# Attention and feed-forward stage of a fused kernel: norm turns by plain and fp8 matmuls, tokens turned mid-turn, first moments taken earlier

### What is the reference?

```python
x = _L0_conv_ref(x, W1, ln_bias, W2, b2, res_scale)  # x: (16, 32, 32, 48); 18 layers of a quaternary switch unit
t = _to_tokens(x)                                     # (16, 1024, 48)
t = t + _L1_attn_ref(_ln_t(t), Wqkv, bqkv, Wff, bff)  # 6 heads, attention without softmax
t = t + _L1_ffn_ref(_ln_t(t), W1, b1, W2, b2)         # q_mul rounds to fp8 (e5m2), q_acc to fp16
...
def _ln_t(v, eps=1e-05):
    m = jnp.mean(v, axis=-1, keepdims=True)
    s = jnp.var(v, axis=-1, keepdims=True)
    return (v - m) / jnp.sqrt(s + eps)
...
def _qlinear(x, W, b):
    y = q_acc(jnp.einsum('bsk,nk->bsn', q_mul(x), q_mul(W)))
    return q_acc(y + q_mul(b))
```

### What was edited?

The first norm is turned (tokens on partitions to channels on partitions) by plain fp32 matmuls against the identity instead of transpose instructions. The second norm is written as fp8 and turned by plain fp8 matmuls against an fp8 identity. The tokens of the next sample are turned by transpose instructions instead of plain fp32 matmuls, and this now happens in the middle of the turn before, with ScalarE's copy of them moved likewise. VectorE takes the first norm's moments ahead of the second's, and the first sample's moments already between the last steps of the convolution. GpSimd computes the first norm's inverse roots ahead of the second norm's work. `keep_warm` has 4 matmuls for 12 at the start of turn 1, and 1 for 3 behind the second norm's turn in turns 1 to 3.

```diff
         low_g(end, -1, 2)
+        meanwhile(dve)
         leave_b(end, -1)
...
-    norm = sb("norm", [P, 2, 2, SPOTS, PAD])
+    norm = sb("norm", [P, 2, SPOTS, PAD])
+
+    norm_8, eye_8 = sb("norm_8", [P, 2, SPOTS, PAD], F8), sb("eye_8", [P, P], F8)
...
         for t in turns():
+            if t.has(NORM_1):
+                inverse_root(t.i - NORM_1, t.slot(NORM_1), 0)
             if t.has(NORM_2):
                 s, k = t.i - NORM_2, t.slot(NORM_2)
                 pool.wait_ge(V["moments"][1], SPOTS // 2 * (s + 1))
                 nc.gpsimd.tensor_tensor(centred[:, k, 1, :, :], normed(s),
                                         moments[:, k, 1, :, 1].unsqueeze(2).to_broadcast([P, SPOTS, CH]), ALU.subtract).then_inc(V["centred"][1], 1)
                 inverse_root(s, k, 1)
-            if t.has(NORM_1):
-                inverse_root(t.i - NORM_1, t.slot(NORM_1), 0)
             if t.has(NORM_2):
                 s, k = t.i - NORM_2, t.slot(NORM_2)
                 pool.wait_ge(V["centred"][1], s + 1)
                 pool.wait_ge(V["rstd"][1], s + 1)
-                nc.gpsimd.tensor_tensor(norm[:, k, 1, :, 0:CH], centred[:, k, 1, :, :],
-                                        rstd[:, k, 1, :].unsqueeze(2).to_broadcast([P, SPOTS, CH]), ALU.mult).then_inc(V["norm"][1], 1)
+                nc.gpsimd.tensor_tensor(norm_8[:, k, :, 0:CH], centred[:, k, 1, :, :],
+                                        rstd[:, k, 1, :].unsqueeze(2).to_broadcast([P, SPOTS, CH]), ALU.mult, saturate=False).then_inc(V["norm"][1], 1)
...
+        def take_in(s):
+
+            act.wait_ge(S["tz"], s + 1)
+            if s == 0:
+
+                act.wait_ge(S["turned_w"], 1)
+            if s >= KEPT:
+                act.wait_ge(S["o"], s - KEPT + 1)
+            nc.scalar.copy(normed(s), turned[:, 0:SPOTS * CH].rearrange("p (j c) -> p j c", c=CH)).then_inc(S["tok"], 1)
...
         for t in turns():
-            if t.has(NORM_1):
-
-                act.wait_ge(S["tz"], t.i + 1)
-                if t.i == 0:
-
-                    act.wait_ge(S["turned_w"], 1)
-                if t.i >= KEPT:
-                    act.wait_ge(S["o"], t.i - KEPT + 1)
-                nc.scalar.copy(normed(t.i), turned[:, 0:SPOTS * CH].rearrange("p (j c) -> p j c", c=CH)).then_inc(S["tok"], 1)
             if t.i == 0:
+                take_in(0)
                 first_weights()
+                nc.scalar.copy(eye_8[:, :], eye, saturate=False).then_inc(S["eye_8"], 1)
                 other_weights()
+                take_in(1)
...
                 nc.scalar.copy(spread_v[:, k, :, :], small[0:AUG, 64:64 + HEADS * CH].rearrange("p (h n) -> p h n", h=HEADS)).then_inc(S["spread_v"], 1)
+            if 0 < t.i < BATCH - 1:
+                take_in(t.i + 1)
             if t.has(EXPAND):
                 s, k = t.i - EXPAND, t.slot(EXPAND)
 
-                after(act, S["xt_ps"], s + 1, S["zeroed"], 5)
+                after(act, S["xt_ps"], s + 1, S["zeroed"], 6)
                 nc.scalar.copy(x_q[:, k, :], norm_ps[:, :], saturate=False).then_inc(S["x_q"], 1)
...
+    def moments_first(dve):
+
+        dve.wait_ge(S["tok"], 1)
+        take_moments(0, 0, 0)
+        variance(dve, 0, 0, 0)
+        centre(0, 0, 0)
+
     def vector(dve):
...
             if t.has(REDUCE):
                 add_bias(t.i - REDUCE, t.slot(REDUCE), 1)
+            if t.has(NORM_1) and t.i > 0:
+                dve.wait_ge(S["tok"], t.i + 1)
+                take_moments(t.i, t.slot(0), 0)
+                variance(dve, t.i, t.slot(0), 0)
             if t.has(NORM_2):
                 dve.wait_ge(S["t2"], t.i - NORM_2 + 1)
                 take_moments(t.i - NORM_2, t.slot(NORM_2), 1)
-                variance(t.i - NORM_2, t.slot(NORM_2), 1)
+                variance(dve, t.i - NORM_2, t.slot(NORM_2), 1)
             if t.has(REDUCE):
                 quantise(t.i - REDUCE, t.slot(REDUCE), 1)
-            if t.has(NORM_1):
-                dve.wait_ge(S["tok"], t.i + 1)
-                take_moments(t.i, t.slot(0), 0)
-                variance(t.i, t.slot(0), 0)
+            if t.has(NORM_1) and t.i > 0:
+                centre(t.i, t.slot(0), 0)
             if t.has(ATTEND):
                 s, k = t.i - ATTEND, t.slot(ATTEND)
                 if s == 0:
@@ -940,8 +959,6 @@
                 dve.wait_ge(S["g_ps"], s + 1)
                 for odd in range(2):
                     nc.vector.tensor_tensor(g[odd * PAD:odd * PAD + AUG, k, :], small[0:AUG, 384:384 + CH], g_bias[:, :], ALU.add).then_inc(S["g"], 1)
-            if t.has(NORM_1):
-                centre(t.i, t.slot(0), 0)
             if t.i == 0:
                 biases()
...
-                nc.vector.tensor_tensor(norm[:, k, 0, :, 0:CH], centred[:, k, 0, :, :],
+                nc.vector.tensor_tensor(norm[:, k, :, 0:CH], centred[:, k, 0, :, :],
                                         rstd[:, k, 0, :].unsqueeze(2).to_broadcast([P, SPOTS, CH]), ALU.mult).then_inc(V["norm"][0], 1)
...
     def turn_in(pe, s):
         a, b = sample(xa, s), sample(xb, s)
         for c in range(2):
-            nc.tensor.matmul(turned[:, c * U4:c * U4 + P], a[:, c, :], eye[:, :], start=True, stop=True)
-            done = nc.tensor.matmul(turned[:, c * U4 + P:(c + 1) * U4], b[:, c, :], eye[0:PB, 0:PB], start=True, stop=True)
+            nc.tensor.transpose(turned[:, c * U4:c * U4 + P], a[:, c, :], eye[:, :])
+            done = nc.tensor.transpose(turned[:, c * U4 + P:(c + 1) * U4], b[:, c, :], eye[0:PB, 0:PB])
         done.then_inc(S["tz"], 1)
...
+        def turn_next(t):
+
+            s = t.i + 1
+            pe.wait_ge(S["tok"], s)
+            pe.wait_ge(conv["evac_a"], STEPS - GROUPS + s // 2 + 1)
+            pe.wait_ge(conv["evac_b"], STEPS - GROUPS + s // 2 + 1)
+            turn_in(pe, s)
+
         last_weights()
         for t in turns():
-            if t.has(0) and t.i > 0:
-                s = t.i
-                pe.wait_ge(S["tok"], s)
-                if s == 1:
-                    pe.wait_ge(S["w_done"], 1)
-                pe.wait_ge(conv["evac_a"], STEPS - GROUPS + s // 2 + 1)
-                pe.wait_ge(conv["evac_b"], STEPS - GROUPS + s // 2 + 1)
-                turn_in(pe, s)
+            if t.i == 0:
+                pe.wait_ge(S["w_done"], 1)
+                turn_next(t)
             if t.i == 1:
 
                 pe.wait_ge(S["w_done"], 5)
                 pe.wait_ge(conv["evac_a"], STEPS)
-                keep_warm(y_ps[:, :], 12)
+                keep_warm(y_ps[:, :], 4)
             if t.i == BATCH:
 
                 pe.wait_ge(S["tok"], BATCH)
@@ -1045,7 +1065,7 @@
 
                     pe.wait_ge(S["g"], 2 * s)
                 for j in range(SPOTS):
-                    done = nc.tensor.matmul(small[0:AUG, 0:AUG], norm[:, k, 0, j, 0:AUG], norm[:, k, 0, j, 0:AUG], start=j == 0, stop=j == SPOTS - 1)
+                    done = nc.tensor.matmul(small[0:AUG, 0:AUG], norm[:, k, j, 0:AUG], norm[:, k, j, 0:AUG], start=j == 0, stop=j == SPOTS - 1)
                 done.then_inc(S["gram_ps"], 1)
                 if t.since(ATTEND, EXPAND - ATTEND + 1):
 
@@ -1054,8 +1074,8 @@
 
                     pe.wait_ge(S["norm_t"], s)
                 for j in range(0, SPOTS, 2):
-                    done = nc.tensor.transpose(norm_ps[:, j * PAD:(j + 2) * PAD],
-                                               norm[:, k, 0, j:j + 2, :].rearrange("p j c -> p (j c)"), eye[:, :])
+                    done = nc.tensor.matmul(norm_ps[:, j * PAD:(j + 2) * PAD],
+                                            norm[:, k, j:j + 2, :].rearrange("p j c -> p (j c)"), eye[:, :], start=True, stop=True)
                 done.then_inc(S["nt_ps"], 1)
             if t.has(ATTEND):
                 s, k = t.i - ATTEND, t.slot(ATTEND)
@@ -1064,8 +1084,11 @@
                 after(pe, S["gram"], s + 1, S["w_done"], 5)
                 nc.tensor.matmul(small[0:AUG, 64:64 + HEADS * CH], gram[:, k, :], value[:, :, :].rearrange("p h n -> p (h n)"),
                                  start=True, stop=True).then_inc(S["y_mm"], 1)
+            if 0 < t.i < BATCH - 1:
+                turn_next(t)
             if t.has(EXPAND):
                 s, k = t.i - EXPAND, t.slot(EXPAND)
+                pe.wait_ge(S["eye_8"], 1)
                 pe.wait_ge(V["norm"][1], s + 1)
                 if t.has(ATTEND):
 
@@ -1074,14 +1097,14 @@
 
                     pe.wait_ge(S["x_q"], s)
                 for j in range(0, SPOTS, 2):
-                    done = nc.tensor.transpose(norm_ps[:, j * PAD:(j + 2) * PAD],
-                                               norm[:, k, 1, j:j + 2, :].rearrange("p j c -> p (j c)"), eye[:, :])
+                    done = nc.tensor.matmul(norm_ps[:, j * PAD:(j + 2) * PAD],
+                                            norm_8[:, k, j:j + 2, :].rearrange("p j c -> p (j c)"), eye_8[:, :], start=True, stop=True)
                 done.then_inc(S["xt_ps"], 1)
             if t.has(ATTEND):
```

(37 more changed lines are left out.)

### Where does the old version spend its time?

One profiled execution on the slowest core, in us unless ns is written; L12 is line 12 of the kernel. 1 busy time (PEld: TensorE's weight loads), 2 busy tenths in 40 slices (PEclk: granted clock), 3 DMA queues, 4 the chain that ended last, 5 costly groups with the idle time before them and its releaser, 6 DMA issues. The chain is left out here.

```text
span 1262.3 us, 18664 instructions
## 1 busy us (share of the span) xinstructions
PE 1216.1 (96%) x5855; PEld 959.5 (76%) x5855; DVE 1015.5 (80%) x2106; ACT 933.2 (74%) x1877; POOL 925.4 (73%) x919
## 2 busy tenths in 40 slices
PE   3699999999999999999999999999999999999996
PEld 3577888888888877888888888888887776777764
DVE  1688888888888888888888888888888888685645
ACT  1677878787878787888878787878888876375445
POOL 3377777778777777777878787877898986485443
PEclk9899999999999999999999999999999999995557
DMA  9124434443444344202443454444344420010001
GB/s 205 36 75 112 115 100 125 115 111 100 125 117 110 100 125 121 55 2 76 124 103 106 120 125 101 110 117 124 101 112 115 119 57 1 1 24 17 19 14 32
DMA packets 88413, 112.58 MB, mean 89 GB/s; under 512 B 25579, under 2 KB 75132, under 8 KB 88316
## 3 DMA queue, kind: packets, MB, share of 16 engines
q1 hardware_dynamic: 87052, 107.26, 33.6%
q0 software_dynamic: 1264, 4.15, 1.2%
HBM read 57.89 MB, written 53.48 MB: 88 GB/s over the span
## 5 line engine op out<-in xcount | busy, mean ns | idle before, releaser
L322 ACT ACTIVATE hidden<-hidden,shift,scale 128x256 f32<-128x256 f32 x864 | 431.3, 539 | 177.9 <-DVE shift L450 177.9
L504 POOL TENSOR_TENSOR scale<-power,half_power 128x6 f32<-128x6 f32 x144 | 191.2, 1328 | 158.6 <-DVE power L441 158.6
L456 DVE TENSOR_TENSOR g_l<-hidden,g_h 128x512 fp32r<-128x512 f32 x432 | 294.1, 681 | 2.9 <-ACT g_h L332 2.7
L435 DVE BATCH_NORM_STATS2 stats<-hidden 128x6 f32<-128x512 f32 x432 | 283.7, 684 | 0.0
L332 ACT CAST g_h<-hidden 128x512 fp32r<-128x512 f32 x432 | 254.0, 588 | 21.8 <-ACT hidden L322 0.4
L511 POOL TENSOR_TENSOR xb_hl<-xb,xb_hl 64x512 fp32r<-64x512 f32 (+1 forms) x168 | 190.8, 1141 | 73.2 <-DVE shift L450 45.3
L518 POOL TENSOR_TENSOR xa_l<-xa,xa_h 128x512 fp32r<-128x512 f32 (+1 forms) x168 | 192.8, 1154 | 11.3
L600 PE MATMUL switched<-g_h,w2a_h 128*128 128x512 f32 x432 | 173.1, 401 | 4.9 <-ACT g_h L332 3.9
L609 PE MATMUL switched<-g_l,w2b 128*128 128x512 f32 x432 | 172.3, 399 | 0.4
L607 PE MATMUL switched<-g_h,w2b 128*128 128x512 f32 x432 | 171.4, 397 | 0.0
L588 PE MATMUL hidden<-xa_h,w1a_l 128*128 128x512 f32 x432 | 171.0, 396 | 0.3 <-DVE xb L372 0.3
(11 more groups left out here) (134 smaller groups left out, 1934.3 us busy)
## 6 DMA issues: line engine op xcount, KB each, us to landing
swap<-new_a SPq DMA_DIRECT2D x64, 512.0 KB, 2.8
xa<-swap SPq DMA_DIRECT2D x128, 192.0 KB, 3.2
swap<-new_b SPq DMA_DIRECT2D x64, 256.0 KB, 3.5
xb<-swap SPq DMA_DIRECT2D x64, 192.0 KB, 4.0
xa<-swap SPq DMA_DIRECT2D x64, 128.0 KB, 3.5
xb<-swap SPq DMA_DIRECT2D x64, 64.0 KB, 3.7
tok<-in_x_dram SPq DMA_DIRECT2D x32, 96.0 KB, 3.2
out_dram<-o SPq DMA_DIRECT2D x32, 96.0 KB, 2.3
```

What stands on the lines that cost most here:

```text
L322: nc.scalar.activation(hidden[:, k, t, :].rearrange("p (l b) -> p b l", b=2)[:, b], hidden[:, k, t, :].rearrange("p (l b) -> p b l", b=2)[ ...
L435: nc.vector.bn_stats(stats[:, k, t, :, :].rearrange("p b s -> p (b s)"), hidden[:, k, t, :]).then_inc(S["stat"], 1)
L456: nc.vector.tensor_tensor(g_l[:, k, t, :], hidden[:, k, t, :], g_h[:, k, t, :].bitcast(F32), ALU.subtract).then_inc(S["gl"], 1)
L504: nc.gpsimd.tensor_tensor(scale[:, st.slot(), :], power[:, st.slot(), :], half_power[:, :], ALU.pow).then_inc(S["rstd"], 1)
```

### What were the times without the change?

| what | value |
|---|---|
| median of 3 runs | 1261.0 us (1259.85 to 1264.16) |
| profiled execution: its time, its span | 1264.77 us, 1262.3 us |
| TensorE busy, share of the span | 1216.1 us, 96% |
| VectorE, ScalarE, GpSimd busy | 1015.5, 933.2, 925.4 us |
| mean granted TensorE clock over the span | 0.95 |

### What happened to the run time?

The edit saved 3.0% of the run time.

The changed kernel takes 1223.38 us (median of 4 executions, 1220.0 to 1226.44); the kernel before took 1260.45 us beside it (4 executions, 1259.85 to 1264.16). The ratio is 0.9699, with a 95% interval from 0.9666 to 0.9732. One thing must be known to read the later ratios: in the later executions, on two chips, the kernel before fell into two groups, one near 1230 us in which TensorE's clock stayed up (the clock-up group), one near 1258 us in which it fell (one execution on each chip lay in between), and the ratios of the experiments leave the second group out.

The account below looks back on a forecast made before the run. TensorE's own order was taken to bound the stage at the low clock, VectorE and GpSimd the turn at the full clock. The sum was 1261 - 36 (clock) - 8 (order) + 1 (slip) = 1218 us, range 1206 to 1258.

Parts of the forecast that it names:

- clock term: Attention and feed-forward stage: eight turns at the low TensorE clock take 12.7 us instead of 8.2, costing about 36 us.
- The new order: Full-clock turn: taking the first inverse root out of the VectorE and GpSimd loop saves 0.7 x 12 = 8 us.
- the start: Start of the stage: 8 of 12 warming matmuls go, 2.0 us, and earlier moments give about 1 us more.
- I expect the clock to stay up in most turns: Attention and feed-forward stage: TensorE's clock stays up in most turns, giving 1218 us; if it falls as before, 1253.
- its two reasons: Why the clock stays up: turns are tighter, and plain matmuls stand amid the long stretches of small matmuls and transposes.
- The cost of the turns: TensorE work per turn: first norm +1.1 us, tokens about -1.0, fp8 saves up to 0.4; near -0.3 us in all.
- The way to a slower end: First turns: fewer warming matmuls lose the clock, five turns at 12.7 us add 23, 1276 us; chance of slower 0.11.

### Why was the prediction right, and where its steps missed?

**The main cause.** Most of the gain is TensorE's clock. In most executions the kernel before lost the full clock (2.4 GHz) and ran at half of it, in the profiled one from 1133 to 1235 us; seven turns of 12.8 to 12.9 us and one of 10.4 us stood where turns of 8.2 us were possible. With the first norm alone turned by plain matmuls instead of transposes, and nothing else changed, all ten executions took 1228.3 to 1233.4 us, median 1230.4, while on the same chip 12 of 19 executions of the unchanged kernel took 1255.5 us or more. The same followed when the transposes were kept and four unread matmuls (1.12 us) were put ahead of them: 1228.8 to 1234.1 us in all ten. Taken in this sequence, about 30 of the 37 us are the clock (1260.5 to 1230.4, not measured side by side) and about 7 the new order with its start (1229.0 to 1222.1 us, measured side by side).

The parts do not simply add up, though. The changed kernel with only the first norm's turn put back to transposes still took 1227.4 us, 33 us below the kernel before, at a clock of 0.66 to 0.76 in mid-stage. So the plain turns are enough to end the long slow stretch, but the rest of the change ends it too, and beside the rest they are worth only 4 to 8 us. Which part of the rest does it is open: the tighter order, the second norm's fp8 turns (plain matmuls too), or the smaller amount of TensorE work in a turn.

The forecast of 1218 us took 43 us off, and 37 came. Its clock term (36 us) was too large. The new order was put at 8 us and the start at 3 us, and together they gave 6.9 us; but the 3 us never entered the sum, which with them would give 1215 us.

**"So the low clock costs about 36 us" was right in kind and somewhat too large.** The unchanged kernel itself shows the price: on one chip its executions with a mean clock of 0.984 to 0.988 have the median 1228.6 us, those at 0.955 or less 1257.7 us. That is 29 us for the same program. The 36 us were read from one profiled execution that took 1264.77 us, more than any of these 19, and were then taken off a median of 1261. The reading was also long by one step: from the first slow gram product at 1133.42 to the ninth at 1233.51 us, eight turns take 100.1 us, not 101.6, which makes the price 34 us. Beside this, the prediction counted every one of the eight turns as won; the changed kernel still dips twice, and its profiled turns with a dip last 10.2 and 9.5 us instead of 7.3 to 7.5. Together that is an estimated 5 us, as much as lies between 1218 and the 1223.4 us measured.

**"I expect the clock to stay up in most turns" was right, but of its two reasons only one is shown to be enough.** The prediction gave tighter turns and the better place of the plain matmuls. The first norm's plain turns in the old, slower order kept the clock at 1.00. The changed kernel with the first norm put back to transposes and the tokens to plain matmuls keeps the tighter order, had a granted clock of 0.56 to 0.66 in mid-stage and took 1239.5 us. So tightness does not hold the full clock; since that kernel still took 21 us less than the one before, and its clock kept coming back, tightness may help it to recover; that was not tested alone. The Trainium skill, page "TensorE: Matmul & The Clock Gate", section "Part 4: PE-mode transpose", says that a transpose "doesn't count as PE-busy the same way". The runs fit that: TensorE was busy 20.00 of 20 us at a clock of 0.50 in the kernel before, and swapping four transposes a turn for four plain matmuls brought the 1.00 back. They do not single out the transposes, as the four unread matmuls beside kept transposes did the same.

**The cost of the turns was mis-sized, with a sum that still came out near.** A plain turn of the first norm was priced from the tokens' turns at 0.42 us a block; it takes 1.09 / 4 = 0.27 us, so the first norm pays 0.5 us more a turn, not 1.1. The tokens' transposes take 0.26 us for a 128-channel block, not the 0.15 of the norm's, and win about 0.6 us, not 1.0 (0.26 + 0.20 + 0.26 + 0.20 against 0.42 + 0.36 + 0.42 + 0.36). The fp8 turn wins 0.26 us. Together -0.4 us a turn, forecast -0.3: the sizes missed in both directions and it was luck that they cancelled. A price from one tile does not hold for another tile of the same shape.

**"The new order takes the first root out of that loop", 8.2 to 7.5 us a turn, was right.** The changed kernel has 7.26 to 7.5 us. The old order with all the new turns stayed at 8.2 us, with both roots (3.85 us) on the chain. What binds now is not what was foreseen: ScalarE's work on the hidden layer stands on the chain with TensorE, and in the turns of 7.5 us VectorE's too.

**The start was mis-sized: 3 us forecast, 2.1 to 2.5 us seen.** From the end of the convolution's last products to the first gram product it takes 5.9 us in the kernel before (1072.87 + 0.70 to 1079.51) and 3.9 us in the changed one (1073.68 + 1.28 to 1078.81), 3.5 us in a second profiled execution of it. The 12 warming matmuls took 2.99 us, the 4 take 1.12 us, and the tokens' cheaper turn gives 0.6 us. Those two make up the whole gain: the earlier moments add none on top, but without them the gram product could hardly start so soon. With the old order and all the new turns it already waited 0.27 us for VectorE's norm with all 12 warming matmuls in place. Counted from the start of the kernel, the first gram product comes only 0.7 us earlier (1078.81 for 1079.51). In that execution the convolution ended 1.4 us later and the granted clock dipped at its end (0.83 from 1060 to 1080 us, 1.00 in the kernel before): a matmul of 512 columns took 0.43 instead of 0.23 us. Five of the eight profiled executions read 0.83 to 0.91 in that stretch, both executions of the changed kernel among them.

**The way to a slower end did not come about.** It was that fewer warming matmuls lose the clock in the first turns. From 1080 to 1120 us the granted clock was 1.00.

**A miss in the experiments.** Taking the plain turns out of the changed kernel was expected to cost over 20 us and cost about 4 to 8 (1227.4 us, executions from 1218.0 to 1234.9). The clock did fall, to 0.66 to 0.76 in stretches of 20 us, but it kept coming back within a turn or two. Why the kernel before stays at half speed for eight turns, while this one alternates, is open.

### What carries over to other kernels?

Where the granted clock falls although TensorE is busy all the time, look at what it is busy with: a transpose that is the cheaper instruction at the full clock (0.15 against 0.27 us here) can be the dearer one for the stage. The Trainium skill, page "Perfetto Trace Analysis", section "Transposes", advises transposes over standard matmuls for such work; here the measurement decides against it for one of three tiles, by some 30 us in the old order and 4 to 8 us in the new; beside those plain turns, transposes of the tokens did no harm (1229.0 us with them in the old order). What one part of a change is worth depends on what stands beside it: take it out of the kernel after as well as putting it into the kernel before. Time a kernel in enough executions to see whether it has two levels, and price a change of order at the full clock, since at half the clock it is hidden behind TensorE.

### What did the runs show of the hardware?

- The same program can keep or lose the clock from one execution to the next. The kernel before lost it, by its times, in all 4 executions beside the changed kernel, and later in 12 of 19 on one chip and in 12 of 24 on another. The two levels lie 28 or 29 us apart, with 2 of these 43 in between.
- With four unread matmuls (1.12 us) added to each turn from the fifth on, beside transposes and small matmuls, the granted clock read 1.00 through the middle of the stage, and ten of ten executions had a mean of 0.981 to 0.990 over the span.
- A turn of a 128x128 fp32 block costs 0.15 us as a transpose and 0.27 us as a plain matmul from the normed tile, but 0.26 and 0.42 us from the convolution's tile. There blocks on 128 and on 64 partitions take turns, while the norm's four stand back to back; whether that is the reason was not tried.
